# Expert rows of a Mamba and mixture-of-experts kernel turned by the DMA that loads them

## The chip, the core and the metric

The kernel runs on one core of a Trainium2 chip. The metric is the device time of one execution in microseconds (us). Engines are called as in the profile: PE is TensorE's matmul, PEld its weight load, DVE is VectorE, ACT is ScalarE, POOL is GpSimd, SP is SyncE. An engine's name with a q behind it (SPq) is its instruction queue.

## The reference

The input x has 16 batches of 512 tokens of 128 numbers, 8192 tokens in all. Two layers follow each other, each with a residual and a normalisation around it:

```
x = x + layernorm(mamba(layernorm(x)))          # in_proj, causal conv, selective scan with 16 states, out_proj
x = x + layernorm(moe(layernorm(x)))
moe: logits = x @ router.T + b;  top 4 of 16 experts, softmax over their logits
     gate = x @ wg[e].T + bg;  up = x @ wu[e].T + bu         # 128 -> 256
     inter = (clip(up, -7, 7) + 1) * min(gate, 7) * sigmoid(1.702 * gate)
     out  = sum over the token's experts of weight * (inter @ wd[e].T + bd)   # 256 -> 128
```

The expert weights come as 4-bit codes with a scale for each 32 of them.

## The kernel before

The program has three stages. A short setup loads weights. `mamba_phase` runs over the 16 batches; beside the scan it routes each token, sorts the token copies by expert and writes them with indirect DMAs of POOL to the HBM tensor `expert_rows` (`rows_d`). One row of it (`ROW`, 388 bf16 elements, 776 bytes) is one token copy: its 128 normalised numbers as three bf16 parts (high, middle, low) of 128 elements each, then an id (where its output goes) and its routing weight, four bytes each. `expert_phase` is the stage that is changed. It works through `NT` = 144 tiles of `TILE` = 256 rows, every tile of one expert. `Combine` then adds up the four copies of each token, normalises and stores.

Every engine runs its own list of instructions in `expert_phase`, and semaphores join the lists. For tile t, with u = t % 8:

- SP (lines 1430 to 1436) looks up the tile's first row in `tab_r`, waits until the scatters of tile t - 8 have landed (`y_out`), and loads 256 rows into slot u of `xr`, two neighbouring rows to a partition. `xr` has `RING` = 8 slots.
- PE (lines 1556 to 1614) does for tile t, in this order: a lookup of the expert; `gate_up(t)`, 12 matmuls of 256 columns into `pG` and `pU` (line 1585), three bf16 parts for each half; `down(t-2)`, six matmuls into `pO` (lines 1599 and 1601); `turn(t+2)`, six transposes of 128x128 blocks of `xr` into `pX` (line 1566). `LEAD` = 2 and `LAG` = 2 set these distances.
- ACT does `glu(t)` (two Silu, line 1487), `evac_y(t-2)` (half of the output times its weight, line 1478) and `evac_x(t+2)`, the copy of the turned rows from `pX` to `xT` (line 1470), which has four slots.
- DVE does `up(t)` (line 1517), `inner(t)` (lines 1524 and 1530) and its half of `evac_y(t-2)` (line 1539).
- POOL scatters the two halves of tile t's output (`yo`, four slots) to `expert_out`, one indirect DMA each (line 1456), by the ids that stand in `xr`.

`evac_y(t)` waits for the scatters of tile t - 4, `down(t)` for `evac_y(t-2)`, `gate_up(t)` for `glu(t-2)` and `up(t-2)`.

Of the kernel before, what the change touches and what calls it, by code (L numbers as in the profile page):

```python
# [21 lines left out]
ACT = mybir.ActivationFunctionType  # L22
AX = mybir.AxisListType

P = 128
# [1340 lines left out]
def expert_phase(nc, keep, rows_d, yk_d, x1_d, out):  # L1366
# [6 lines left out]
    bds = keep["bds"]  # L1373
    tab_e, tab_r = keep["tab_e"], keep["tab_r"]
    RING = 8
    LEAD, LAG = 2, 2
    with ExitStack() as ctx:
        def sb(name, shape, dt=F32):
            return ctx.enter_context(nc.sbuf_tensor(name, shape, dt))
# [5 lines left out]
        def sem(name):  # L1385
            return ctx.enter_context(nc.semaphore(name))

        xr = sb("xr", [P, RING, 2, ROW], BF16)
        xT = sb("xT", [P, 4, 3 * TILE], BF16)
        sg = sb("sg", [P, 2, FH * TILE])  # L1390
        ut = sb("ut", [P, 2, FH * TILE])
        it = sb("it", [P, 2, FH * TILE])
# [3 lines left out]
        pG = [bank(f"pG{i}") for i in range(2)]  # L1396
        pU = [bank(f"pU{i}") for i in range(2)]
        pO = [bank(f"pO{i}") for i in range(2)]
        pick_made, xT_ps, xT_ready, g_ps, u_ps = (
            sem(n) for n in ("pick_made", "xT_ps", "xT_ready", "g_ps", "u_ps"))  # L1400
        u_ready, sg_ready, glu_ready, it_ready, o_ps, y0_ready, y1_ready, e_passed = (
            sem(n) for n in ("u_ready", "sg_ready", "glu_ready", "it_ready", "o_ps", "y0_ready",
                             "y1_ready", "e_passed"))
# [1 line left out]
        y_out = [sem(f"y_out{q}") for q in range(4)]  # L1405
        combine = Combine(nc, ctx, keep, yk_d, x1_d, out,
                          [t[:].bitcast(F32) for t in pX] + [t[:] for t in pG], y_out,
                          ((xT_ready, NT), (sg_ready, NT)))
        block = ctx.enter_context(nc.Block())

        def schedule(eng, tile):
# [4 lines left out]
        def early(t, k):  # L1416
            return isinstance(t, int) and t < k

        def late(t, k):
            return isinstance(t, int) and t >= NT - k  # L1420

        def scattered(t, u):

            if isinstance(t, int):
                return 32 * (t // 4 + 1)
            return (t - u) * 8 + (u // 4) * 32 + 32

        @block.sync
        def _(sp):
            def tile(t, u):  # L1430
                row = sp.value_load(tab_r[0:1, bass.ds(t, 1)], min_val=0, max_val=NE * REGION)

                if not early(t, RING):
                    sp.wait_ge(y_out[u % 4], scattered(t - RING, u))
                sp.dma_start(xr[:].bitcast(U32)[:, u], rows_d[bass.ds(row, TILE), :].rearrange(
                    "(p s) c -> p s c", s=2)).then_inc(rows_in[u], 16)

            schedule(sp, tile)
            combine.sync(sp)

        @block.gpsimd
        def _(pool):

            nc.gpsimd.memset(pick[:], 0.0).then_inc(pick_made, 1)
            for part in range(3):
                pool.wait_ge(pick_made, part + 1)
                nc.gpsimd.affine_select(out=pick[:], in_=pick[:], compare_op=ALU.not_equal,
                                        fill=1.0, base=-32 * part, pattern=[[0, P]],
                                        channel_multiplier=1).then_inc(pick_made, 1)

            def tile(t, u):
                ids = xr[:].bitcast(U32)
                for sx, y_ready in ((0, y0_ready), (1, y1_ready)):
                    pool.wait_ge(y_ready, t + 1)
                    pool.sem_inc(e_passed, 1)
                    nc.gpsimd.indirect_dma_start(  # L1456
                        yk_d, bass.IndirectOffsetOnAxis(ap=ids[:, u, sx, ID:ID + 1],
                                                        axis=0),
                        yo[:, u % 4, sx, :], None, bounds_check=TOKENS * TOPK - 1,
                        oob_is_err=False).then_inc(y_out[u % 4], 16)  # L1460

            schedule(pool, tile)

        @block.scalar
        def _(act):
            def evac_x(t, u):
                act.wait_ge(xT_ps, t + 1)
                if not early(t, 4):
                    act.wait_ge(u_ps, t - 3)
                nc.scalar.activation(xT[:, u % 4], pX[u % 2][:, 0:3 * TILE], ACT.Copy  # L1470
                                     ).then_inc(xT_ready, 1)

            def evac_y(t, u):
                act.wait_ge(o_ps, t + 1)
                if not early(t, 4):
                    act.wait_ge(y_out[u % 4], scattered(t - 4, (u - 4) % RING))
                weight = xr[:].bitcast(F32)[:, u, :, WEIGHT]
                nc.scalar.activation(yo[:, u % 4, 0], pO[u % 2][:, 0:DM], ACT.Copy,  # L1478
                                     scale=weight[:, 0:1]).then_inc(y0_ready, 1)

            def glu(t, q):
                e = act.value_load(tab_e[0:1, bass.ds(t, 1)], min_val=0, max_val=NE - 1)
                act.wait_ge(g_ps, t + 1)
                if not early(t, 2):
                    act.wait_ge(it_ready, t - 1)
                for h in range(FH):
                    last = nc.scalar.activation(  # L1487
                        sg[:, q, h * TILE:(h + 1) * TILE], pG[q][:, h * TILE:(h + 1) * TILE],
                        ACT.Silu, scale=SIG_SCALE, bias=keep["bg"][:, bass.ds(e * FH + h, 1)])
                last.then_inc(sg_ready, 1)  # L1490

            def tile(t, u):
                glu(t, u % 2)
                if not early(t, LAG):
                    evac_y(t - LAG, (u - LAG) % RING)
                if not late(t, LEAD):
                    evac_x(t + LEAD, (u + LEAD) % RING)

            for t in range(LEAD):
                evac_x(t, t)  # L1500
            schedule(act, tile)
            for t in range(NT - LAG, NT):
                evac_y(t, t % RING)
            combine.scalar(act)

        @block.vector
        def _(dve):
# [25 lines left out]
            def evac_y(t, u):  # L1533
                dve.wait_ge(y0_ready, t + 1)
                if not early(t, 4):
                    dve.wait_ge(y_out[u % 4], scattered(t - 4, (u - 4) % RING))
                dve.sem_inc(e_passed, 1)
                weight = xr[:].bitcast(F32)[:, u, :, WEIGHT]
                nc.vector.tensor_scalar(yo[:, u % 4, 1], pO[u % 2][:, DM:2 * DM], weight[:, 1:2],
                                        None, ALU.mult).then_inc(y1_ready, 1)  # L1540

# [12 lines left out]
        def _(pe):  # L1554
            mm = nc.tensor.matmul

            def turn(t, u):
                turns = 16 * (t // RING + 1) if isinstance(t, int) else (t - u) * (
                    16 // RING) + 16
                pe.wait_ge(rows_in[u], turns)  # L1560
                if not early(t, 2):
                    pe.wait_ge(xT_ready, t - 1)
                for part in range(3):
                    for sx in range(2):
                        at = (part * 2 + sx) * P
                        last = nc.tensor.transpose(pX[u % 2][:, at:at + P],  # L1566
                                                   xr[:, u, sx, part * DM:(part + 1) * DM],
                                                   identb[:])
                last.then_inc(xT_ps, 1)

            def expert_of(t):
                return pe.value_load(tab_e[0:1, bass.ds(t, 1)], min_val=0, max_val=NE - 1)

# [1 line left out]

            def gate_up(t, u, e):
                q = u % 2
                pe.wait_ge(xT_ready, t + 1)
                for m, (ps, done, left) in enumerate(((pG, g_ps, sg_ready), (pU, u_ps, u_ready))):
                    if not early(t, 2):  # L1580
                        pe.wait_ge(left, t - 1)
                    pe.sem_inc(e_passed, 1)
                    for h in range(FH):
                        for part in range(3):
                            last = mm(ps[q][:, h * TILE:(h + 1) * TILE],  # L1585
                                      w_all[:, bass.ds(m * 4 * CW + (e * FH + h) * P, P)],
                                      xT[:, u % 4, part * TILE:(part + 1) * TILE],
                                      start=(part == 0), stop=(part == 2))
                    last.then_inc(done, 1)

# [15 lines left out]
            def tile(t, u):  # L1606
                held[u] = expert_of(t)
                if u < LAG and not early(t, LAG):
                    held[u - LAG] = expert_of(t - LAG)
                gate_up(t, u, held[u])  # L1610
                if not early(t, LAG):
                    down(t - LAG, u % 2, held[u - LAG])
                if not late(t, LEAD):
                    turn(t + LEAD, (u + LEAD) % RING)

            for t in range(LEAD):
                turn(t, t)
            pe.wait_ge(pick_made, 4)
            schedule(pe, tile)
            for t in range(NT - LAG, NT):  # L1620
# [185 lines left out]
```

## Time and profile before

| what | value |
|---|---|
| time, median of 3 runs | 1800.61 us (1799.57 to 1800.7) |
| the profiled execution's own time | 1796.95 us |
| its span, from the first to the last instruction | 1795.1 us |
| busy over the span | PE 1447.6 us (81%), DVE 1541.7 (86%), ACT 1015.6 (57%), POOL 1216.3 (68%) |
| granted TensorE clock, mean | 0.917 |
| first load of the expert stage | 1294.24 us |
| first gate_up matmul | 1299.10 us |
| first and last scatter of the expert stage issued | 1307.86 and 1710.07 us |

The profile is of one execution, whose own time is 3.66 us under the median of the runs. Times in it are microseconds from the start of the span. A timeline row gives start, length, engine, line, operation, output and inputs, how often it was done in a row, and in brackets how long the engine sat idle before it and what ended that. "issue" there means that nothing that the profile records was waited for. The clock (PEclk) is the share of full speed that TensorE was granted.

### The profile page before, as it was taken

How to read it: one execution, taken by the hardware profiler on the slowest of the kernel's cores; microseconds unless marked ns; L12 is line 12 of the kernel's file. 1: busy time of each engine (PE TensorE's matmuls, PEld its weight loads, DVE VectorE, ACT ScalarE, POOL GpSimd, SP SyncE). 2: the span in 40 equal slices, each digit the busy share in tenths (PEclk: the TensorE clock that was granted, in tenths of full speed). 3: DMA queues.
4: the chain of work that ended last, by engine and by line, in shares of the span. 5: the costliest groups of instructions: out<-in, count | busy, mean ns of one | idle time of the engine just before them, and what ended most of it. 6: DMA issues, size and time to landing. Idle time of an engine off the chain costs nothing. (4 is left out here: it accounts for less than half of the span.)

```text
span 1795.1 us, 27271 instructions
## 1 busy us (share of the span) xinstructions
PE 1447.6 (81%) x6976; PEld 830.4 (46%) x6976; DVE 1541.7 (86%) x2440; ACT 1015.6 (57%) x1864; POOL 1216.3 (68%) x1042
## 2 busy tenths in 40 slices
PE   3688888788878977878878787765099999999966
PEld 1333333333333333333433333322099999999922
DVE  3799999999999999999999999997377777777746
ACT  2765664755656656566475564643176666666611
POOL 2155587777877877778777787787667666767700
PEclk9698998898998999899899899898599999999989
DMA  6112132222322222222223231221433444444378
GB/s 71 54 71 88 58 105 78 87 104 75 105 81 101 84 87 94 86 96 86 96 80 110 75 105 69 88 90 51 139 105 117 117 116 118 119 118 119 105 265 274
DMA packets 139304, 183.51 MB, mean 102 GB/s; under 512 B 47683, under 2 KB 113999, under 8 KB 130966
## 3 DMA queue, kind: packets, MB, share of 16 engines
q1 hardware_dynamic: 108054, 133.75, 23.8%
q0 software_dynamic: 21504, 42.26, 7.0%
q10 hardware_dynamic: 9600, 5.79, 1.1%
q8 instruction: 63, 1.03, 0.2%
q14 instruction: 83, 0.68, 0.1%
HBM read 127.21 MB, written 56.60 MB: 102 GB/s over the span
## 5 line engine op out<-in xcount | busy, mean ns | idle before, releaser
L722 POOL TENSOR_TENSOR hc<-hs_wd,cs_bd 128x1024 f32<-128x1024 f32 x256 | 612.8, 2394 | 196.0 <-DVE hs_wd L893 181.4
L893 DVE TENSOR_TENSOR_SCAN hs_wd<-dA,pD 128x1024 f32<-128x1024 f32 x256 | 584.8, 2284 | 7.3
L1233 PE MATMUL pY<-hc,ident 128*128 128x512 f32 x1024 | 547.3, 656 | 4.2 <-POOL hc L722 3.4
L1456 POOL DMA_INDIRECT expert_out<-yo,xr x288 | 284.1, 987 | 131.9 <-issue 103.9
L882 DVE TENSOR_TENSOR pD<-du,pB 128x1024 f32<-128x1024 f32 x256 | 313.2, 1224 | 21.0 <-DVE hs_wd L893 2.3
L1233 PEld LDWEIGHTS pY<-hc,ident 128*128 128x128 f32 x1024 | 209.6, 209 | 201.5 <-issue 185.0
L566 ACT ACTIVATE dA<-delta,a_neg 128x512 f32<-128x512 f32 x256 | 182.9, 714 | 193.0 <-DVE hs_wd L893 100.4
L772 POOL DMA_INDIRECT expert_rows<-rows,slu x224 | 229.5, 1024 | 79.2 <-POOL rows L764 34.6
L1224 PE MATMUL pB<-bcs,sel 96*128 96x512 bf16 x256 | 106.2, 416 | 184.7 <-DVE pD L882 184.4
L1517 DVE TENSOR_SCALAR ut<-pU,bu 128x256 f32<-128x256 f32 x288 | 126.3, 479 | 112.9 <-PE pU L1585 112.2
L569 ACT ACTIVATE dA<-delta,a_neg 128x511 f32<-128x511 f32 x256 | 180.9, 706 | 0.0
L1601 PE MATMUL pO<-hs_wd,it 128*128 x1152 | 175.4, 288 | 0.0
L1224 PEld LDWEIGHTS pB<-bcs,sel 96*128 96x128 bf16 x256 | 25.6, 100 | 312.9 <-DVE pD L882 287.6
L1601 PEld LDWEIGHTS pO<-hs_wd,it 128*128 128x128 f32 x1152 | 151.8, 192 | 3.3
L1470 ACT ACTIVATE xT<-pX 128x768 bf16<-128x768 bf16 x144 | 116.8, 811 | 35.7 <-PE pX L1566 35.7
L1175 PE MATMUL pP<-hT,wc 128*128 128x512 f32 x256 | 127.2, 621 | 11.2 <-ACT lin L504 9.9
L1487 ACT ACTIVATE sg<-pG,bg 128x256 f32<-128x256 f32 x288 | 121.0, 471 | 7.0 <-PE pG L1585 5.6
L1585 PE MATMUL pG<-xT,w_all 128*128 128x256 bf16 x864 | 118.8, 274 | 3.5 <-issue 1.3
L1478 ACT ACTIVATE yo<-pO,xr 128x128 f32<-128x128 f32 x144 | 52.9, 368 | 118.6 <-PE pO L1601 117.8
L1585 PE MATMUL pU<-xT,w_all 128*128 128x256 bf16 x864 | 118.5, 274 | 0.0
L1566 PE MATMUL pX<-identb,xr 128*128 128x128 bf16 x864 | 72.8, 221 | 41.3 <-DMA xr<-expert_rows 41.2
L1530 DVE SCALAR_TENSOR_TENSOR it<-ut,sg 128x512 f32<-128x512 f32 x144 | 99.8, 693 | 5.0
(207 smaller groups left out, 1957.5 us busy)
## 6 DMA issues: line engine op xcount, KB each, us to landing
cs_bd<-c_rows SPq DMA_DIRECT2D x64, 1024.0 KB, 4.6
xr<-expert_rows SPq DMA_DIRECT2D x144, 194.0 KB
yk<-expert_out SPq DMA_DIRECT2D x16, 1024.0 KB, 8.2
expert_out<-yo,xr POOLq DMA_INDIRECT x288
xa<-in_L_attn_x_dram SPq DMA_DIRECT2D x16, 256.0 KB, 2.8
xb<-in_L_attn_x_dram SPq DMA_DIRECT2D x16, 256.0 KB, 3.2
x_mid<-x1s SPq DMA_DIRECT2D x16, 256.0 KB, 2.4
xm<-x_mid SPq DMA_DIRECT2D x16, 256.0 KB, 5.7
```

What stands on the lines that cost most here:

```text
L566: nc.scalar.activation(buf[:, 0:L], delta[:, p, 0:L], ACT.Exp, scale=a_neg[:, 0, n:n + 1])
L569: nc.scalar.activation(buf[:, L + 1:], delta[:, p, L + 1:], ACT.Exp, scale=a_neg[:, 1, n:n + 1]).then_inc(S["da_ready"], 1)
L722: nc.gpsimd.tensor_tensor(hc[:, n % RING].rearrange("p (h l) -> p h l", h=HALF), hs[:, n % RING].rearrange("p (h l) -> p h l", h=HALF), cs ...
L772: nc.gpsimd.indirect_dma_start(rows_d, bass.IndirectOffsetOnAxis(ap=slu[:, p, c:c + 1], axis=0), words[:, j, :], None).then_inc(S["sc_done ...
L882: nc.vector.tensor_tensor(pD[:].rearrange("p (h l) -> p h l", h=HALF), du[:, p], pB[n % 2][:].rearrange("p (o l) -> p o l", o=1).to_broadc ...
L893: nc.vector.tensor_tensor_scan(hs[:, n % RING], dA[:, n % RING], pD[:], 0.0, ALU.mult, ALU.add).then_inc(S["h_done"], 1)
L1175: last = mm(pP[:], wc[:, k, h * P:(h + 1) * P], hT[:, k:k + L], start=(k == 0), stop=(k == TAPS - 1))
L1224: mm(pB[n % 2][:], sel[:, n, :], bcs[:, p], start=True, stop=True).then_inc(S["b_ps"], 1)
L1233: last = mm(pY[:, h * L:(h + 1) * L], ident[:], hc[:, n % RING, h * L:(h + 1) * L], start=(n == 0), stop=(n == NS - 1))
L1456: nc.gpsimd.indirect_dma_start(yk_d, bass.IndirectOffsetOnAxis(ap=ids[:, u, sx, ID:ID + 1], axis=0), yo[:, u % 4, sx, :], None, bounds_che ...
L1585: last = mm(ps[q][:, h * TILE:(h + 1) * TILE], w_all[:, bass.ds(m * 4 * CW + (e * FH + h) * P, P)], xT[:, u % 4, part * TILE:(part + 1) * ...
L1601: last = mm(dst, it[:, q, h * TILE + sx * P:h * TILE + (sx + 1) * P], wd32[:, bass.ds((e * FH + h) * DM, DM)], start=False, stop=(h == FH ...
```

## The change

`xr` is gone. SP issues two DMAs for each tile in its place. The first is a transposing DMA that reads the 256 rows x 384 bf16 elements of the tile and writes them turned, as three parts of 128 partitions x 256 columns, into slot u of `xT`, which now has eight slots; it waits until `gate_up` of tile t - 8 is done. The second loads the ids and weights, 8 bytes for each row, into the small tensor `meta`; it waits for the scatters of tile t - 8 as the load before did. Both count on `rows_in`, and PE waits for both (32) before `gate_up(t)`. `turn` on PE and `evac_x` on ACT are gone, with their semaphores and `LEAD`. A column of `xT` is now the tile's row of the same number, and `meta` is laid out to match. POOL, ACT and DVE read ids and weights from `meta`. The bytes of `expert_rows` and all arithmetic stay as they were.

```diff
-        xr = sb("xr", [P, RING, 2, ROW], BF16)
-        xT = sb("xT", [P, 4, 3 * TILE], BF16)
+        meta = sb("meta", [P, RING, 2, 2], U32)
+        xT = sb("xT", [P, RING, 3, TILE], BF16)
...
                 if not early(t, RING):
+                    sp.wait_ge(u_ps, t - RING + 1)
+                sp.dma_start_transpose(
+                    xT[:, u], rows_d.bitcast(BF16)[bass.ds(row, TILE), 0:3 * DM]
+                    ).then_inc(rows_in[u], 16)
+                if not early(t, RING):
                     sp.wait_ge(y_out[u % 4], scattered(t - RING, u))
-                sp.dma_start(xr[:].bitcast(U32)[:, u], rows_d[bass.ds(row, TILE), :].rearrange(
-                    "(p s) c -> p s c", s=2)).then_inc(rows_in[u], 16)
+                sp.dma_start(meta[:, u], rows_d[bass.ds(row, TILE), ID:WEIGHT + 1].rearrange(
+                    "(s p) c -> p s c", s=2)).then_inc(rows_in[u], 16)
...
-            def evac_x(t, u):
-                act.wait_ge(xT_ps, t + 1)
-                if not early(t, 4):
-                    act.wait_ge(u_ps, t - 3)
-                nc.scalar.activation(xT[:, u % 4], pX[u % 2][:, 0:3 * TILE], ACT.Copy
-                                     ).then_inc(xT_ready, 1)
...
-            def turn(t, u):
...
-                for part in range(3):
-                    for sx in range(2):
-                        at = (part * 2 + sx) * P
-                        last = nc.tensor.transpose(pX[u % 2][:, at:at + P],
-                                                   xr[:, u, sx, part * DM:(part + 1) * DM],
-                                                   identb[:])
-                last.then_inc(xT_ps, 1)
...
-                pe.wait_ge(xT_ready, t + 1)
+                pe.wait_ge(rows_in[u], 32 * (t // RING + 1))
...
-                                      xT[:, u % 4, part * TILE:(part + 1) * TILE],
+                                      xT[:, u, part],
```

On PE, between the down projection of one tile and the gate and up matmuls of the next, the program before has, in its order:

```order
L1599 ISA
L1599 MATMUL pO<-bds,pick 128x128
L1601 ISA
L1601 MATMUL pO<-hs_wd,it 128x128
L1601 ISA
L1601 MATMUL pO<-hs_wd,it 128x128
L1599 MATMUL pO<-bds,pick 128x128
L1601 MATMUL pO<-hs_wd,it 128x128 x2
L1566 MATMUL pX<-identb,xr 128x128 x6
L1572 TENSOR_LOAD tab_e
L1572 ISA x2
L1585 ISA
```

and the changed program, whose line numbers are its own:

```order
L1577 ISA
L1577 MATMUL pO<-bds,pick 128x128
L1579 ISA
L1579 MATMUL pO<-hs_wd,it 128x128
L1579 ISA
L1579 MATMUL pO<-hs_wd,it 128x128
L1577 MATMUL pO<-bds,pick 128x128
L1579 MATMUL pO<-hs_wd,it 128x128 x2
L1550 TENSOR_LOAD tab_e
L1550 ISA x2
L1563 ISA
```

The six transposes are gone, and nothing else moved: the lookup of the next tile's expert follows the down projection directly.

On SP, the list for one tile before, in the middle of the expert stage (the ISA row with a name is the wait on that semaphore):

```order
L1431 TENSOR_LOAD tab_r
L1431 ISA x2
L1435 ISA [waits y_out0]
L1435 DMA xr<-expert_rows 128x388
```

and in the changed program:

```order
L1430 TENSOR_LOAD tab_r
L1430 ISA x2
L1434 ISA [waits u_ps]
L1434 DMA_TRANSPOSE xT<-expert_rows 128x3x256
L1439 ISA [waits y_out0]
L1439 DMA meta<-expert_rows 128x2x2
```

SP has one DMA more and one wait more for each tile, and the turned load of tile t + 1 stands behind tile t's wait for its scatters.

## Rows read from the trace of the kernel before

**Rows 1.** chain of waits that ended last from 1230 us on, by line.

```profile
by line: PE pO L1601 24.3%; PE pG L1585 17.0%; PE pU L1585 16.3%; PE pX L1566 8.5%; DMA yk<-expert_out 5.7%; PE pO L1599 2.8%; issue 2.0%; PE pG L1705 2.0%; DVE nrm L1753 1.6%; PE pX L1705 1.6%; DMA xr<-expert_rows 1.1%; DVE stc L1740 1.0%;
```

**Rows 2.** windows: stretch, length, busy PE, PEld, DVE, ACT, POOL; PEclk, DMA, GB/s.

```profile
1310.00:1700.00 390.00, 386.69 (x3886) 361.00 (x3885) 301.05 (x695) 269.67 (x556) 273.92 (x279) 1.00 0.41 117
```

**Rows 3.** timeline of PE, one tile: start, length, line, operation, [idle before].

```profile
1506.72 0.50 PE L1566 MATMUL pX<-identb,xr 128*128 128x128 bf16 x6
1507.06 0.82 PE L1585 MATMUL pG<-xT,w_all 128*128 128x256 bf16 x6
...
1509.82 0.82 PE L1585 MATMUL pG<-xT,w_all 128*128 128x256 bf16 x6
```

**Rows 4.** timeline of PE at the stage's end, gate_up of the last two tiles.

```profile
1697.28 0.82 PE L1585 MATMUL pG<-xT,w_all 128*128 128x256 bf16 x6
...
1699.71 0.82 PE L1585 MATMUL pG<-xT,w_all 128*128 128x256 bf16 x6
```

**Rows 5.** timeline of DVE, two tiles at the stage's start.

```profile
1306.36 0.88 DVE L1517 TENSOR_SCALAR ut<-pU,bu 128x256 f32<-128x256 f32 x2 [0.20 <-DVE it L1530]
...
1308.65 0.88 DVE L1517 TENSOR_SCALAR ut<-pU,bu 128x256 f32<-128x256 f32 x2
```

**Rows 6.** timeline of POOL: first scatter of the stage, then two in its middle.

```profile
1307.86 1.35 POOL L1456 DMA_INDIRECT expert_out<-yo,xr  x1 [12.83 <-ACT yo L1478]
...
1509.43 0.97 POOL L1456 DMA_INDIRECT expert_out<-yo,xr  x1 [0.30 <-issue]
1510.92 0.97 POOL L1456 DMA_INDIRECT expert_out<-yo,xr  x1 [0.52 <-issue]
```

**Rows 7.** timeline of POOL after a pause: first and last of eight scatters.

```profile
1468.10 0.97 POOL L1456 DMA_INDIRECT expert_out<-yo,xr  x1 [2.63 <-DVE yo L1539]
...
1477.07 1.18 POOL L1456 DMA_INDIRECT expert_out<-yo,xr  x1 [0.30 <-issue]
```

**Rows 8.** timeline of POOL at the stage's end: first and last of eight scatters.

```profile
1701.15 0.97 POOL L1456 DMA_INDIRECT expert_out<-yo,xr  x1 [0.52 <-issue]
...
1710.07 0.97 POOL L1456 DMA_INDIRECT expert_out<-yo,xr  x1 [0.30 <-issue]
```

**Rows 9.** who SP waited for, 1310 to 1700 us (total us, times, longest).

```profile
SPq L1435 <- DMA expert_out<-yo,xr: 227.8, 114, 9.0
```

**Rows 10.** chain of waits, in order of time, after the same POOL pause.

```profile
1470.65 2.62 DMA expert_out<-yo,xr
1473.43 3.65 DMA xr<-expert_rows
```

**Rows 11.** SP: eight loads issued in a row, and all loads (ns min/median/max).

```profile
1294.24 8.12 SPq L1435 DMA_DIRECT2D xr<-expert_rows  x8
...
L1435 SPq DMA_DIRECT2D xr<-expert_rows x144: 337/338/373, 1294.2 to 1691.6; - x144
```

**Rows 12.** timeline of SP at the start: issues of loads with 2048 runs each.

```profile
19.22 2.00 SPq L404 DMA_DIRECT2D hs_wd<-fn_gate_proj_scales_dram  x1
...
28.72 1.35 SPq L406 DMA_DIRECT2D hs_wd<-fn_down_proj_blocks_dram  x1
```

**Rows 13.** DMA queues 1300 to 1650 us: packets, MB, share; and issues.

```profile
q1 hardware_dynamic: 17785, 24.55, 27.2%
q0 software_dynamic: 7749, 15.14, 12.6%
...
xr<-expert_rows SPq DMA_DIRECT2D x124, 194.0 KB
```

**Rows 14.** DMA queue in 17.5 to 22 us, most pieces small.

```profile
q1 hardware_dynamic: 3183, 0.66, 72.7%
```

**Rows 15.** DMA queue in 8.4 to 11.5 us, pieces of a few bytes.

```profile
q1 hardware_dynamic: 2424, 0.03, 43.5%
```

**Rows 16.** windows of the first stage (columns as in Rows 2).

```profile
560.00:580.00 20.00, 14.30 (x45) 6.21 (x45) 19.43 (x35) 11.14 (x22) 12.76 (x11) 0.80 0.24 84
680.00:700.00 20.00, 16.22 (x40) 6.01 (x39) 19.29 (x30) 17.43 (x31) 15.74 (x14) 1.00 0.31 105
```

More of the change, by code:

```diff
@@ L1375, in expert_phase @@
     RING = 8
-    LEAD, LAG = 2, 2
+    LAG = 2
     with ExitStack() as ctx:
@@ L1398, in expert_phase @@
         pO = [bank(f"pO{i}") for i in range(2)]
-        pick_made, xT_ps, xT_ready, g_ps, u_ps = (
-            sem(n) for n in ("pick_made", "xT_ps", "xT_ready", "g_ps", "u_ps"))
+        pick_made, g_ps, u_ps = (sem(n) for n in ("pick_made", "g_ps", "u_ps"))
         u_ready, sg_ready, glu_ready, it_ready, o_ps, y0_ready, y1_ready, e_passed = (
@@ L1407, in expert_phase @@
                           [t[:].bitcast(F32) for t in pX] + [t[:] for t in pG], y_out,
-                          ((xT_ready, NT), (sg_ready, NT)))
+                          ((sg_ready, NT),))
         block = ctx.enter_context(nc.Block())
@@ L1451, in tile @@
             def tile(t, u):
-                ids = xr[:].bitcast(U32)
                 for sx, y_ready in ((0, y0_ready), (1, y1_ready)):
@@ L1456, in tile @@
                     nc.gpsimd.indirect_dma_start(
-                        yk_d, bass.IndirectOffsetOnAxis(ap=ids[:, u, sx, ID:ID + 1],
+                        yk_d, bass.IndirectOffsetOnAxis(ap=meta[:, u, sx, 0:1],
                                                         axis=0),
@@ L1476, in evac_y @@
                     act.wait_ge(y_out[u % 4], scattered(t - 4, (u - 4) % RING))
-                weight = xr[:].bitcast(F32)[:, u, :, WEIGHT]
+                weight = meta[:].bitcast(F32)[:, u, :, 1]
                 nc.scalar.activation(yo[:, u % 4, 0], pO[u % 2][:, 0:DM], ACT.Copy,
@@ L1495, in tile @@
                     evac_y(t - LAG, (u - LAG) % RING)
[L1496 to L1500, printed above, removed]
             schedule(act, tile)
@@ L1537, in evac_y @@
                 dve.sem_inc(e_passed, 1)
-                weight = xr[:].bitcast(F32)[:, u, :, WEIGHT]
+                weight = meta[:].bitcast(F32)[:, u, :, 1]
                 nc.vector.tensor_scalar(yo[:, u % 4, 1], pO[u % 2][:, DM:2 * DM], weight[:, 1:2],
@@ L1555, in _ @@
             mm = nc.tensor.matmul
-            def turn(t, u):
[L1558 to L1562, printed above, removed]
-                for part in range(3):
-                    for sx in range(2):
-                        at = (part * 2 + sx) * P
-                        last = nc.tensor.transpose(pX[u % 2][:, at:at + P],
-                                                   xr[:, u, sx, part * DM:(part + 1) * DM],
-                                                   identb[:])
-                last.then_inc(xT_ps, 1)
             def expert_of(t):
@@ L1612, in tile @@
                     down(t - LAG, u % 2, held[u - LAG])
[L1613 to L1617, printed above, removed]
             pe.wait_ge(pick_made, 4)
```

## The prediction

> **What bounds the kernel now.** The change touches only the expert stage, from the first load at 1294.24 us to the last scatter, issued at 1710.07 us [rows 8, 11]. Three views are read in this order: the chain of waits (which work ended last), the windows (how full each engine is), and the timeline of one tile.
>
> The chain from 1230 us on is PE nearly alone: pO 24.3%, pG 17.0%, pU 16.3%, and the transposes, pX, 8.5% [rows 1]. In 1310 to 1700 us PE is busy 386.69 of 390 us at a clock of 1.00 (the higher level, 2.4 GHz); DVE has 301.05 us, ACT 269.67, POOL 273.92 and the DMA engines a share of 0.41 [rows 2]. So PE bounds it, and a tile costs what PE needs: gate_up starts at 1507.06 and at 1509.82, 2.76 us apart [rows 3]. Over the whole stage, the 287 steps between 288 scatters take 1710.07 - 1307.86 = 402.21 us [rows 6, 8], 2.80 us for a tile (two steps). The 0.04 us above 2.76 are pauses, one of them POOL's below.
>
> POOL looks 70% full, which misleads: an indirect DMA is recorded with 0.97 us, and behind it comes an idle 0.30 us "issue" that never gets shorter [rows 6]. Whether a scatter can come faster than every 1.27 us is the question that decides the gain, and the trace holds two trials. After a pause of 2.63 us POOL catches up: eight scatters from 1468.10 to 1477.07, 8.97 / 7 = 1.281 us each [rows 7]. At the end of the stage, with outputs waiting, eight come from 1701.15 to 1710.07, 1.274 us each [rows 8]. In steady work every second gap is 0.52 us in place of 0.30 [rows 6], which makes 1.27 + 1.49 = 2.76: POOL waits for PE, but by 0.22 us only.
>
> **The change, part by part.**
>
> *Transposes removed from PE.* A turn is 1507.06 - 1506.72 = 0.34 us of PE's time for each tile [rows 3] (its record, 0.50 us, overlaps the next). The trace shows the program without it: tiles 142 and 143 have nothing to turn, and their gate_ups stand 1699.71 - 1697.28 = 2.43 us apart [rows 4]. So PE needs 2.76 - 0.33 = 2.43 us. Taken alone that is 144 x 0.33 = 48 us.
>
> *What is late next.* DVE, when it catches up at the stage's start, does a tile in 1308.65 - 1306.36 = 2.29 us [rows 5]: no bound. ACT loses its copy and has room. POOL needs 2 x 1.274 to 2 x 1.281, 2.55 to 2.56 us: it becomes the bound, and 0.12 us for each tile of PE's gain is lost in waiting for it. With 1.277 us a step, 287 steps take 366.5 us, a saving of 402.2 - 366.5 = 35.7 us. One record in rows 7 has 1.18 us in place of 0.97; if one step in 20 is like it, that takes back 287 / 20 x 0.21 = 3 us. I take **-33 us**.
>
> *Does the load keep up in latency?* The ring of eight slots closes over the scatter: a load of tile t waits for the scatters of t - 8. After the pause above, the late scatter took 2.62 us to land and the load behind it 3.65 [rows 10]; that held PE once, because before the change the rows are needed two tiles ahead of gate_up. Now they are needed at gate_up itself, 2 x 2.55 = 5.1 us later. From one landed scatter round to the next: load 3.65; gate_up, two more tiles of PE and down, 2 x 2.55 + 2.43 = 7.5; the two output halves about 1 (estimate); both scatters 2.55; landing 2.62: together 17.3 us against 8 x 2.55 = 20.4. The ids' DMA is in this ring; the turned load is issued one tile earlier. It fits unless the ids take 3.1 us, or the turned load 5.6 us, longer than that plain load.
>
> *SP.* Eight loads issued in a row take (8.12 - 0.34) / 7 = 1.11 us each, lookup included, of which the DMA instruction is 0.338 [rows 11]. SP now has that loop (its DMA is the ids'), one more wait, some 0.1 us, and the turning instruction, T: 1.21 + T. No transposing DMA is in this trace. T is at least what a plain load of 128 runs takes, 0.34 us [rows 11], and the longest issues of plain DMAs are 1.35 and 2.00 us, with 2048 runs [rows 12]. The turned load reads 768 pieces (256 rows x 3), between these and nearer to the first: I take 0.34 + (1.35 - 0.34) x 640 / 1920 = 0.7 us. SP then needs 1.9 us, under 2.55, and costs nothing. It waits 227.8 us of the same 390 now [rows 9]. It would hold the stage from T = 1.34 us, and lose all gain from T = 1.59 us. The Trainium skill puts this higher (DMA: Bandwidth & Descriptors, Why a DMA increments its semaphore by 16 and not by 1, its table of older issue costs): 512 sequencer cycles for a copy, 631 for a small transposing DMA, and 262,144 for one of 8192 blocks, or 32 a block. If a block is 16 rows of 256 bytes (my reading of what that page tells of corrupted transposes), there are 48 here, 2167 cycles, and with 0.338 us for the copy's 512 T is 1.43 us, an estimate: SP would need 2.64 us and the sum come to 1781. I keep the value from the rows, as no run here shows a block's price.
>
> *DMA engines.* A plain load costs 27.2% of 16 x 350 us over 124 loads, 12.3 us of one engine; scatters cost 12.6%, 5.7 us for each tile [rows 13]. For the turned load the low end is pieces of its reads: 72.7% of 16 x 4.5 us over 3183 pieces of 207 bytes is 16.4 ns each [rows 14], and 768 of them 12.6 us. The high end is that a turned write falls apart into 32-byte pieces at the price of the smallest, 43.5% of 16 x 3.1 us over 2424, 8.9 ns [rows 15]: 6144 pieces, 55 us. The ids add 256 x 8.9 ns = 2.3 us. So 20.6 us for each tile at the low end, of 16 x 2.55 = 40.8, a share of 0.50; 63 us at the high end, 3.9 us a tile. I take the low end, as the rows of 207 bytes are nearest in size to the pieces read, and keep the high one for a rival.
>
> *Start and end.* The first tile saves a turn and a copy, about 1 us, and waits for a turned load and the ids: counted as nothing. The combine stage is untouched.
>
> Sum against the profiled execution's own 1796.95 us: 1764 us. The median of the runs is 3.66 us higher: 1800.61 - 33 = **1768 us**.
>
> **Rivals.**
>
> *SP's queue becomes the bound.* It has T of 1.34 us or more. For it: issues of 1.35 and 2.00 us exist [rows 12], and a lookup, two waits and two DMAs stand in one list. Against: SP now idles 58% of the stretch [rows 9]. At T = 2.00 a tile takes 3.21 us: 144 x (3.21 - 2.80) = +59, 1860 us; at 1.59 us nothing changes.
>
> *The DMA engines become the bound, slower than before.* Place: the turned writes into `xT`. Over 2.80 us a tile the engines have 44.8 us; less 5.7 and 2.3 that leaves 36.8 for the turned load, 48 ns for each of 768 pieces. From there on the kernel is slower; at the high end, 3.9 us, it is 144 x 1.1 = +160, 1960 us. For it: the small pieces of [rows 14, 15] move few bytes for their time. Against: they are cheap by the piece.
>
> *The blocks are turned one after another.* If one engine's worth of work is done at a time, a tile takes the 12.3 us of [rows 13] unshared: 144 x 9.5 = +1370, about 3170 us. The trace neither shows nor excludes such a path. A rule of the Trainium skill points this way (VectorE: DVE Perf Modes, The three transpose paths): a 128x128 bf16 block takes 1309 ns by DMA and 390 on TensorE, and TensorE is to be used if PSUM will do. Six in succession are 7.85 us a tile, 144 x 5.05 = +727, 2528 us. The trace has TensorE at 0.34 us for all six.
>
> *POOL gives nothing.* If scatters that come without waiting take 1.18 us each second time, as the last one in rows 7, the two are 1.27 + 1.48 = 2.75 us, and the time stays at 1799. Against: seven steps of rows 8 average 1.274.
>
> A modifier, not a case: PE will wait 0.12 us in each tile. The first stage, with PE waiting more, shows both a granted clock of 0.80 and of 1.00 for 20 us [rows 16]. At 0.90 PE would need 2.43 / 0.90 = 2.70 us, and the gain shrinks to 14 us, 1786 us.
>
> **Chances and range.** POOL-bound, as forecast: 0.58 (1758 to 1788 with the clock's price). SP 0.12 (1768 to 1860). DMA engines 0.17 (1790 to 1960). One after another 0.07. POOL gives nothing 0.06. Measurement tells 0.2%, 3.6 us, from no change. Faster: 0.58 and 0.05 of SP's, 0.63. Within: 0.06, and 0.01 of SP's, 0.07. Slower: 0.06 of SP's, 0.17 and 0.07, 0.30. The range 1756 to 1865 leaves out half of the DMA case, the serial case and little else, 0.18.
>
> **What would show it.** Right: gate_up every 2.55 us, scatters at 1.27 to 1.28 with no gap of 0.52, PE's idle time before gate_up or down about 0.12 a tile, SPq still waiting for scatters, DMA share about 0.5. SP's rival: SPq without waits, its transposing rows over 1.3 us. DMA's: PE waits for `xT`, share above 0.9. A forecast of this kind is wrong if gate_up waits for its load at all in the steady stretch.

## The result and the profile after

The changed kernel takes 1796.25 us (median of 15 runs, 1789.52 to 1797.94), the kernel before 1800.05 us (15 runs). The ratio is 0.997, with a 95% interval of 0.9959 to 0.998: faster, by 0.3%. The forecast was 1768 us, so the sign was right and nearly nine tenths of the gain are missing. The profiled execution has a span of 1789.6 us against 1795.1.

The page's chain of waits, by engine and then by line, as shares of the whole span:

```profile
SPq 18%; issue 4%; PE 3%; DMA 2%; DVE 1%; ACT 0%; ACTq 0%; DVEq 0%
SPq L1434 10%; SPq L1439 4%; SPq L1430 3%; DMA yk<-expert_out 1%; PE pX L1679 1%; DMA meta<-expert_rows 1%; PE pG L1679 1%; PE pO L1579 0%; PE pG L1563 0%; PE pU L1563 0%; DVE nrm L1727 0%; DVE res L1736 0%; DVE stc L1714 0%; PE pO L1577 0%; DVE mvc L1720 0%
```

SP's queue is the longest entry, 18% of the span, or some 320 us in a stage of 400; PE, which held almost all of that stage in [rows 1], has 3%. SP never waited for anything in 1310 to 1700 us: the view of its waits is empty there, where [rows 9] had 227.8 us. Its own timeline (start, length, line, operation) shows why:

```profile
1337.91 0.42 SPq L1439 DMA_DIRECT2D meta<-expert_rows  x1
1339.06 1.24 SPq L1434 DMA_TRANSPOSE xT<-expert_rows  x1
1340.50 0.43 SPq L1439 DMA_DIRECT2D meta<-expert_rows  x1
1341.66 2.43 SPq L1434 DMA_TRANSPOSE xT<-expert_rows  x1
1344.29 0.43 SPq L1439 DMA_DIRECT2D meta<-expert_rows  x1
1345.59 1.23 SPq L1434 DMA_TRANSPOSE xT<-expert_rows  x1
```

From one turning issue to the next, 1339.06 to 1341.66, is 2.60 us, and all of it is work of SP's list: 1.24 us for the turning instruction, 0.20 of register work and the wait instruction, 0.43 for the ids' DMA, and 0.73 for the next lookup and its gaps. The issue at 1341.66 is a long one, 2.43 us. All issues of each kind (ns, minimum, median, maximum):

```profile
L1434 SPq DMA_TRANSPOSE xT<-expert_rows x144: 1226/1237/2821, 1294.2 to 1689.6; - x144
```

and the ids' issues:

```profile
L1439 SPq DMA_DIRECT2D meta<-expert_rows x144: 391/427/1211, 1295.8 to 1691.1; - x144
```

Over the 143 steps between turning issues the median is 2.60 us and the mean 2.765. The difference is mainly 28 long issues (over 1.2 times the median of their kind) among the 288, which add 20.3 us together over the medians of their kinds, as summed from SP's timeline. The mean is what a tile costs, since POOL goes at the same pace:

```profile
1307.45 1.04 POOL L1459 DMA_INDIRECT expert_out<-yo,meta  x1 [12.39 <-ACT yo L1474]
...
1705.25 0.97 POOL L1459 DMA_INDIRECT expert_out<-yo,meta  x1 [0.31 <-issue]
```

287 steps in 397.8 us, 2.77 us a tile, against 402.2 and 2.80 in [rows 6, 8]. PE did get its transposes off:

```profile
1503.94 0.82 PE L1563 MATMUL pG<-xT,w_all 128*128 128x256 bf16 x6
...
1506.37 0.82 PE L1563 MATMUL pG<-xT,w_all 128*128 128x256 bf16 x6
...
1510.72 1.41 PE L1563 MATMUL pG<-xT,w_all 128*128 128x256 bf16 x6 [1.77 <-DMA meta<-expert_rows]
```

Two gate_ups stand 2.43 us apart, as in [rows 4], until PE runs out of rows and waits 1.77 us for the ids' DMA. Who waited for whom, 1310 to 1700 us (us, times, longest):

```profile
PEld pG L1563 <- issue: 47.6, 68, 2.0
PE pG L1563 <- DMA meta<-expert_rows: 29.0, 39, 1.8
```

The window that answers to [rows 2]:

```profile
1310.00:1700.00 390.00, 354.31 (x3090) 319.12 (x3088) 307.89 (x702) 169.48 (x421) 277.96 (x281) 1.00 0.63 119
```

PE is busy 354.31 us of 390 where it was 386.69. The DMA share is 0.63, not full, against 0.41 before.

### The profile page after: what moved, and what is told of

Same layout as the page of the kernel before. It is cut to its first block and busy times, and to the rows that moved or that the text cites. A ratio compares the mean times of both kernels' runs of the same rounds, so it can differ in the third digit from the quotient of the medians.

```text
span 1789.6 us, 25404 instructions
## 1 busy us (share of the span) xinstructions
PE 1416.0 (79%) x6112; PEld 785.2 (44%) x6112; DVE 1546.3 (86%) x2440; ACT 909.8 (51%) x1720; POOL 1219.2 (68%) x1042
## 5 line engine op out<-in xcount | busy, mean ns | idle before, releaser
L1459 POOL DMA_INDIRECT expert_out<-yo,meta x288 | 285.0, 989 | 126.2 <-issue 67.0
L1563 PEld LDWEIGHTS pG<-xT,w_all 128*128 x864 | 78.5, 99 | 98.9 <-issue 90.6
L1474 ACT ACTIVATE yo<-pO,meta 128x128 f32<-128x128 f32 x144 | 53.0, 368 | 120.8 <-PE pO L1579 120.0
L1563 PEld LDWEIGHTS pU<-xT,w_all 128*128 x864 | 85.4, 99 | 10.6
```

What stands on the lines that cost most here:

```text
L1459: nc.gpsimd.indirect_dma_start(yk_d, bass.IndirectOffsetOnAxis(ap=meta[:, u, sx, 0:1], axis=0), yo[:, u % 4, sx, :], None, bounds_check=TO ...
L1563: last = mm(ps[q][:, h * TILE:(h + 1) * TILE], w_all[:, bass.ds(m * 4 * CW + (e * FH + h) * P, P)], xT[:, u, part], start=(part == 0), sto ...
```

## The experiments

Each kernel is the changed one with one edit, except where it says otherwise; all medians are of 4 runs, with their ratio to the kernel before, timed on the same chip (1799.94 to 1801.43 us). The changed kernel was timed beside one of 1800.05 us.

**Ids on ACT.** SP issues the turned load alone; ACT looks the row up, waits for the scatters and issues the ids' DMA three tiles ahead.

```diff
-                if not early(t, RING):                      # on SP
-                    sp.wait_ge(y_out[u % 4], scattered(t - RING, u))
-                sp.dma_start(meta[:, u], ...).then_inc(rows_in[u], 16)
...
+                if not late(t, 3):                          # on ACT, behind evac_y
+                    load_meta(t + 3, (u + 3) % RING)
```

> Theory S: the changed kernel is held by SP's own list, one turning issue of 1.24 us, one ids issue of 0.42 us and about 0.9 us of lookup, waits and register work for each tile, 2.57 us at best and 2.77 on average. With the ids' DMA on ACT's queue SP needs about 2.0 us, POOL's 2.55 us becomes the bound, and the time falls to 1765 to 1772 us (ratio to before 0.981 to 0.984), gate_up every 2.55 us. Theory D: the DMA engines (busy share 0.63, 1071 packets a tile) make the turned load late and stretch its issue; the same packets still move, so the time stays within 4 us of the changed kernel's 1796 (ratio 0.996 to 1.000).

Measured: 1768.85 us, 0.9819 (0.9794 to 0.9844). POOL's first and last scatter in its timeline:

```profile
1307.22 1.04 POOL L1455 DMA_INDIRECT expert_out<-yo,meta  x1 [10.49 <-ACT yo L1470]
...
1681.43 0.97 POOL L1455 DMA_INDIRECT expert_out<-yo,meta  x1 [0.30 <-issue]
```

What SP waited for in 1310 to 1690 us:

```profile
SPq L1434 <- PE pU L1570: 66.4, 103, 2.3
```

287 steps in 374.2 us, 1.304 us a scatter, 2.61 a tile, and SP waits for PE again. Moving 0.4 us of issue and 0.2 of register work to another queue gives 27 us, while the same packets move. Theory S holds, and theory D fails.

**Plain load.**

```diff
-                sp.dma_start_transpose(xT[:, u], ...)
+                sp.dma_start(xT[:, u] ..., ... "(p s) c -> p s c", s=2)
```

> The rows are loaded as they lie, not turned, so gate and up work on untransposed rows and the output means nothing; every other instruction stays. Theory S: SP's loop falls to about 1.6 us, POOL is the bound at 2.55 us a tile, 1765 to 1770 us (0.981 to 0.984). Theory D says the same of this run. If instead POOL or something else cannot go below 2.7 us a tile, the time stays at 1790 to 1799.

Measured: 1764.76 us, 0.9804 (0.9778 to 0.983).

```profile
1310.01 1.15 POOL L1460 DMA_INDIRECT expert_out<-yo,meta  x1 [10.92 <-ACT yo L1475]
...
1679.00 0.97 POOL L1460 DMA_INDIRECT expert_out<-yo,meta  x1 [0.30 <-issue]
```

369.0 us for 287 steps, 1.286 us each. Its output means nothing, as its rows are not turned. In time it is the kernel that the forecast described, one in which the load costs SP little (0.55 us to issue), and it comes out 3 us from the forecast.

**A second lookup on SP.**

```diff
+                sp.value_load(tab_r[0:1, bass.ds(t, 1)], ...)
                 row = sp.value_load(tab_r[0:1, bass.ds(t, 1)], ...)
```

> SP looks each row number up twice, about 0.5 us more in its list for each tile and nothing else. Theory S: all of it lands on the end, 144 x 0.5 = 72 us, so 1860 to 1875 us (ratio 1.033 to 1.042). Theory D: SP would have room, under 10 us more.

Measured: 1863.64 us, 1.0352 (1.0319 to 1.0384), 67 us over the changed kernel. Steps of SP in its timeline:

```profile
1501.64 1.22 SPq L1435 DMA_TRANSPOSE xT<-expert_rows  x1
...
1504.90 1.24 SPq L1435 DMA_TRANSPOSE xT<-expert_rows  x1
...
1508.07 1.30 SPq L1435 DMA_TRANSPOSE xT<-expert_rows  x1
```

3.26 and 3.17 us here; over the stage the median step is 3.15 us where the changed kernel has 2.60, and the time grew by 0.47 us for each tile. Most of what is added to SP's list is added to the tile.

**One part of three turned.**

```diff
-                    xT[:, u], rows_d.bitcast(BF16)[bass.ds(row, TILE), 0:3 * DM]
+                    xT[:, u, 0:1], rows_d.bitcast(BF16)[bass.ds(row, TILE), 0:DM]
```

> Only the first of the three parts is loaded and turned, and the matmuls read it three times, so the sums are those of the high part alone. It tells what the turning issue is made of. If its length goes with the blocks, it falls from 1.24 us to about 0.6 us (a fixed 0.3 and 0.3 for 16 blocks), SP needs 1.9 us and theory S gives POOL's bound, 1765 to 1770 us. If the length is fixed, it stays near 1.2 us and by theory S so does the time, 1785 to 1797 us; theory D then gives 1765 to 1770, because the packets are nearly halved.

Measured: 1778.46 us, 0.9881 (0.9856 to 0.9907). The turning issues:

```profile
L1434 SPq DMA_TRANSPOSE xT<-expert_rows x144: 1117/1124/2320, 1293.3 to 1673.3; - x144
```

With a third of the bytes the issue is 1.12 us against 1.24, so it is nearly fixed. The kernel leaves out the middle and low parts. The time fell further than I expected of a fixed issue, and less than theory D said: 0.11 us a tile off SP's list is 16 us, and 18 were measured. The long issues stayed, 30 of them.

**Turned in two issues.** Parts 0 and 1 by one DMA, part 2 by another, PE waiting for 48.

> The turned load is split into two, parts 0 and 1 by the first DMA and part 2 by the second; bytes and blocks are the same. A fixed price of 1.06 us for each turning instruction and 0.06 for each part gives 1.18 + 1.12 in place of 1.24, so with register work 1.2 us more in SP's list for each tile: 144 x 1.2 = 170 us, 1950 to 1985 us (ratio 1.083 to 1.10). If the price goes with bytes or blocks, under 0.2 us a tile, 1797 to 1825 us.

Measured: 1976.96 us, 1.097 (1.0943 to 1.0998). The first and the second turning issue of a tile:

```profile
L1434 SPq DMA_TRANSPOSE xT<-expert_rows x144: 1217/1227/2313, 1293.9 to 1872.3; - x144
L1437 SPq DMA_TRANSPOSE xT<-expert_rows x144: 1130/1156/2132, 1295.4 to 1873.7; - x144
```

1.23 us for two parts and 1.16 for one: the same bytes in two instructions cost 181 us more. Most of the price belongs to the instruction.

**A fixed source row.**

```diff
-                    xT[:, u], rows_d.bitcast(BF16)[bass.ds(row, TILE), 0:3 * DM]
+                    xT[:, u], rows_d.bitcast(BF16)[0:TILE, 0:3 * DM]
```

> The turned load always reads the first 256 rows of the first expert's region, at an address known beforehand, so the outputs of the other tiles are those of wrong rows; ids and weights are the right ones. One part turned took 1.12 us and three parts 1.24, so about 1.06 us of the turning issue is fixed. If that is the computed address, the issue falls to about 0.6 us, SP needs 2.0 us and the time goes to 1765 to 1772 us. If it belongs to the turning instruction itself, it stays at 1.2 us and the time within 6 us of 1796.

Measured: 1780.86 us, 0.9882 (0.9863 to 0.99). SP's timeline:

```profile
1500.36 1.24 SPq L1434 DMA_TRANSPOSE xT<-expert_rows  x1
...
1502.86 1.22 SPq L1434 DMA_TRANSPOSE xT<-expert_rows  x1
```

The kernel reads the wrong rows for every tile but the first. The issue stays at 1.23 us: its price isn't the computed address. The time fell by 15 us nevertheless, more than the 6 I allowed: the step is 2.50 us, 0.1 us less for each tile and 14 us over the stage. The edit takes only the address out of SP's list, so this is most likely its register work.

**Ids on ACT and a second lookup on SP.**

> The kernel with ids on ACT, and SP looking each row up twice. With ids on ACT, SP's loop is about 1.95 us against POOL's 2.55, so 0.6 us are free. Theory S: the second lookup, 0.5 us, is absorbed: within 4 us of the 1769 us of ids on ACT, where the same lookup cost 67 us beside ids on SP. If SP still holds the stage there, 20 us or more are added.

Measured: 1772.32 us, 0.9843 (0.9811 to 0.9874). The lookup that cost 67 us costs 3.5 here, and the intervals of the two ratios overlap. Once SP's list is shorter than POOL's, it has room.

**SP's loop rolled.**

```diff
-            schedule(sp, tile)
+            for t in range(RING):
+                tile(t, t)
+            with sp.Fori(1, NT // RING) as i:
+                for u in range(RING):
+                    tile(i * RING + u, u)
```

> SP's list for tiles 8 to 143 is a loop of eight tiles instead of 136 written-out ones; the work is the same. In the changed kernel 28 of 288 issues on SP last far longer than the others (20 us in all). Theory F: SP's instructions arrive late from memory, because its list is long; then a loop whose body stays small takes most of the long issues away, fewer than 8 remain, and 10 to 20 us go unless the loop's own register work takes them back. Theory R: the DMA rings or the descriptor generator hold the issue now and then; the count stays at 20 to 30 and the time at 1790 to 1800 us or above.

Measured: 1819.0 us, 1.0096 (1.0078 to 1.0113). 27 long issues remain, 18.8 us in all, so theory F falls. The median step of SP is 2.81 us in place of 2.60: the loop lengthens SP's list.

**PE's loop rolled.** The same edit for PE's list, which shortens the program in memory but not the work.

> PE's list for tiles 8 to 143 becomes a loop of eight tiles; SP and all else are as in the changed kernel. There, long issues on SP (28 of 288, 20 us in all) come at about the rate of the 16 KB instruction fetches of queue q8 (31 in the stage), one in each 4.5 tiles, whatever the number of bytes turned and with SP's own loop rolled too. Theory I: those fetches are PE's instructions, and while one occupies its DMA engine for about 1.2 us, an issue on SP has to wait for that engine. With PE rolled the q8 fetches of the stage go and the long issues with them: fewer than 8 remain, and the time falls by 12 to 20 us from 1796, to 1776 to 1785. Theory R: the long issues have another cause, or q8 is another engine's list: the count stays above 20 and the time within 6 us of 1796.

Measured: 1777.29 us, 0.987 (0.9849 to 0.9891). Instruction fetches of queue q8 in 1310 to 1650 us (packets, MB, share):

```profile
q8 instruction: 3, 0.05, 0.1%
```

All turning issues:

```profile
L1434 SPq DMA_TRANSPOSE xT<-expert_rows x144: 1226/1232/2147, 1296.0 to 1672.8; - x144
```

The same window of the changed kernel has this, with the two data queues and the turned loads:

```profile
q1 hardware_dynamic: 131706, 24.42, 48.7%
q0 software_dynamic: 7872, 15.38, 14.8%
q8 instruction: 28, 0.46, 0.6%
...
xT<-expert_rows SPq DMA_TRANSPOSE x123
```

With 28 fetches in this window down to 3, the long issues go from 28 to 6 and their sum from 20.3 to 3.2 us: 17 of the 19 us gained. The two also meet in time. In the changed kernel 42 of the 288 issues overlap a packet of q8, and 26 of these are long; of the other 246 two are. The long issue at 1341.66 us, for one, has this in its window (1341.6 to 1344.2 us):

```profile
q8 instruction: 1, 0.02, 3.3%
```

So the fetches are PE's instructions and they cost time on SP, as theory I has it. Its other half, that the issue waits for the one DMA engine that the fetch holds, was not tested.

**The kernel before, with PE's loop rolled.**

> The kernel before the change, with PE's list for tiles 8 to 135 rolled into a loop of eight tiles. If the 19 us that the same edit gave the changed kernel came through SP's issues (theory I), nearly none of it is here, since SP waits 58% of the time and PE is the bound: 1796 to 1803 us, with no issue on SP longer than before. If rolling PE's list is a gain of its own, the time falls by 10 to 20 us here too.

Measured: 1813.67 us, 1.0087 (1.0067 to 1.0106), slower by 14 us, more than I allowed for a run with nearly no effect. Its issues on SP were never long (337, 338 and 373 ns, as in [rows 11]). In 1310 to 1700 us PE sits idle before `gate_up` for 17.0 us in 32 pauses of the kind "issue", where the kernel before has 1.0 us in 4: where PE is the bound, the loop's own work costs about that; where SP is, removing PE's fetches gives 19 us. So rolling is no gain of its own.

This run also limits what the fetches do. The kernel before has no fewer of them, in 1300 to 1650 us:

```profile
q8 instruction: 35, 0.57, 0.7%
```

Thirteen of its 144 loads are issued while one is under way, and none takes over 373 ns. With the plain load, which has 30 fetches in 1310 to 1650 us, SP's two kinds of issue are

```profile
L1434 SPq DMA_DIRECT2D xT<-expert_rows x144: 548/554/712, 1298.3 to 1660.3; - x144
L1440 SPq DMA_DIRECT2D meta<-expert_rows x144: 382/388/1078, 1299.2 to 1661.2; - x144
```

with 8 long ones that add 2.5 us, and the ids' issues on ACT, beside turned loads on SP and 30 fetches, are

```profile
L1488 ACTq DMA_DIRECT2D meta<-expert_rows x144: 383/385/448, 1295.9 to 1666.3; - x144
```

A fetch is therefore not enough: delays of the size seen in the changed kernel came only on the queue that also holds the turned loads. Why is open.

**Ids on ACT and PE rolled.**

> Ids on ACT and PE's list rolled. POOL bounds the kernel with ids on ACT at 2.61 us a tile on average (1.304 us a scatter from the first to the last), against the 1.275 at which scatters run when nothing holds them. Theory I: part of the difference is delay by fetches; 3 to 8 us less than the 1769 of ids on ACT. Theory R: no difference, or a few us more by the loop's register work on PE, which has 0.1 us a tile to spare.

Measured: 1765.82 us, 0.9817 (0.9797 to 0.9837). Its median is the lowest of the kernels that compute the whole reference, but the interval can't tell it from ids on ACT alone. Both are 1.8% faster than the kernel before, and 1.5 to 1.7% under the changed one by their medians.

## Why the prediction was right and wrong, point by point

**What bounded the kernel before** was PE, as forecast, and taking the turn away gave PE the 2.43 us a tile of [rows 4].

**POOL as the next bound** was right as a mechanism: with SP relieved, the kernel is at 1765 to 1769 us and a scatter takes 1.286 to 1.304 us, against 1.277 plus 3 us in the sum. POOL's idle time in the kernel with ids on ACT, 1310 to 1690 us, is nearly all the 0.30 us behind each scatter (us, times, longest):

```profile
POOL expert_out L1455 <- issue: 43.6, 141, 0.5
POOL expert_out L1455 <- DVE yo L1538: 36.6, 120, 0.3
```

No run made a scatter cheaper, so POOL as the bound there is read from these rows and not shown by an experiment. It isn't what bounds the changed kernel.

**SP's queue** is the step that failed, by the size of one term. T was put at 0.7 us, by laying a plain load's issue between those of 128 and 2048 runs. It is 1.24 us at the median and 1.34 on average. The reason given, nearness in the number of pieces read, was the wrong scale: the experiments show some 1.1 us for the instruction, whatever it moves, and little for the pieces. The upper end of the interpolation was weak too. In the view of [rows 12] the load ahead of the one of 2.00 us has 2048 runs as well, and is issued in 0.50 us, so those lengths do not go by the number of runs alone:

```profile
18.68 0.50 SPq L400 DMA_DIRECT2D hs_wd<-fn_gate_proj_blocks_dram  x1
```

The rest of the list was 1.21 us in the sum and is 1.36: the ids' issue takes 0.43 us in place of 0.338, and a second DMA brings register work of its own. Together 2.60 us, already over POOL's 2.55. The rival "SP's queue becomes the bound" had this mechanism, its threshold of T (1.34, or 1.19 with the true rest) and a chance of 0.12; it was the one that came true. Of its signs, SPq without waits was there, and turning rows over 1.3 us only as the average.

**The long issues** were in no case. At T = 1.24 the rival's own sum, 1.21 + T = 2.45 us, would have stayed under POOL's bound. That the stage ended at 2.77 us a tile is 2.60, plus 0.14 for the long issues (20.3 us over 143 steps), plus 0.03 in small gaps. By the run with PE's loop rolled, 0.12 of the 0.14 go back to PE's instruction fetches. That the kernel is faster at all, as forecast, is luck: SP's 2.77 us a tile, which the forecast had at 1.9, happens to lie 0.03 under the 2.80 of before.

**The cycle counts** of the Trainium skill (DMA: Bandwidth & Descriptors, Why a DMA increments its semaphore by 16 and not by 1) are 631 for a transposing DMA of small size from HBM and 262,144 for one of 8192 blocks, which the table lists for SBUF to SBUF, while the load here comes from HBM. The prediction's estimate from them was T = 1.43 us and a time of 1781. The measured 1.24 is nearer to that than to my 0.7, but the parts disagree. If a block is 16 rows of 256 bytes, 16 blocks take 1.12 us and 48 take 1.24. On a straight line between them a block costs about 3.5 ns (0.11 us over 32), not the 21 ns of 32 such cycles, and the fixed part is 1.07 us, not 0.42. The line is rough, as 32 blocks take 1.23. The Trainium skill's 1309 ns for one 128x128 block by DMA (VectorE: DVE Perf Modes, The three transpose paths) is near the price of one instruction here, not of a block: six blocks together took 1.24 us to issue, and the rival that turned them one after another did not come about.

**The DMA engines** were not the bound, as forecast, though the work was put too low. In the kernel with ids on ACT the turned loads and the ids have a queue each (packets, MB, share of 16 engines over 340 us, and the issues):

```profile
q1 hardware_dynamic: 108166, 26.59, 47.8%
...
q10 hardware_dynamic: 35632, 0.28, 7.2%
...
xT<-expert_rows SPq DMA_TRANSPOSE x136
meta<-expert_rows ACTq DMA_DIRECT2D x130, 2.0 KB
```

47.8% of 16 x 340 us over 136 loads is 19.1 us of one engine for a turned load, against 12.6 forecast and 12.3 for the plain one before; the ids are 3.0 us against 2.3.

**Latency, start, the clock.** The ring of eight slots was no limit, as SP never waited for it. By the prediction's own sign it was wrong once `gate_up` waits for its load in the steady stretch, and it does, 29.0 us in 39 times. The first scatter came 0.4 us earlier. The granted clock stayed at 1.00 although PE's busy share fell to 91%.

## What to carry to other kernels

Count a queue's list like an engine's: instructions, waits and lookups, at their measured lengths, against the next bound. An operation that no row shows has an unknown fixed price first of all; interpolating by its size assumes that away. A transposing DMA is worth its price in few, large instructions, on a queue with time to spare: here 192 KB for 1.24 us, and only with the ids' DMA on ACT did the 48 us taken from PE (an estimate) turn into 31 us of time or more.

## What the runs showed of the hardware

A transposing DMA held SP 1.12 to 1.16 us for 256x128 bf16 elements, 1.23 for 256x256 and 1.24 for 256x384, with a fixed or a computed source row. A plain load of the same 192 KB held it 0.55 us. With turned loads in SP's queue, an issue there lasted up to 1.6 us longer while a 16 KB fetch of PE's instructions was under way; the loads of the kernel before, with as many fetches, never did, and with the plain load it was at most 0.7 us. That the fetch holds one of the 16 DMA engines for which the issue then waits was not shown.
